# The sum of two product halves: on TensorE with a ScalarE copy in 43 of 78 list slots, in place of a VectorE addition

**Profile.** How to read it: one execution, slowest core, us unless ns; L and a number is a source line. 1 busy time by engine, 2 the same in 40 slices (tenths; PEclk the granted TensorE clock), 3 DMA queues, 4 the chain that set the end, 5 groups by cost and what they waited for, 6 DMA issues and landing times. The chain is left out here.

```text
span 526.9 us, 10057 instructions
## 1 busy us (share of the span) xinstructions
PE 402.4 (76%) x3128; PEld 327.9 (62%) x3128; DVE 355.9 (68%) x1148; ACT 255.4 (48%) x515; POOL 209.1 (40%) x268
## 2 busy tenths in 40 slices
PE   2442569999999976878988888886788799999820
PEld 1432368887888855656665656554477788888710
DVE  4888224546876858999999999666065654457836
ACT  2520135755556443766565665654445255555400
POOL 4457734573543301221223334032046457335522
PEclk9999979999999965999798989887699799999965
DMA  9513501113111017950000000000212111133131
GB/s 283 220 40 88 190 26 55 42 51 91 43 44 31 22 51 236 324 165 22 14 19 12 12 11 23 1 21 11 51 35 57 37 52 49 51 92 87 57 103 40
DMA packets 32690, 37.69 MB, mean 72 GB/s; under 512 B 4992, under 2 KB 27520, under 8 KB 32240
## 3 DMA queue, kind: packets, MB, share of 16 engines
q1 hardware_dynamic: 27632, 27.32, 17.4%
q0 software_dynamic: 4544, 9.35, 5.4%
q10 hardware_dynamic: 464, 0.38, 0.4%
HBM read 26.64 MB, written 20.36 MB: 89 GB/s over the span
## 5 line engine op out<-in xcount | busy, mean ns | idle before, releaser
L489 POOL DMA_INDIRECT expert_y<-stage x78 | 77.7, 996 | 120.5 <-DVE stage L1590 119.1
L1134 ACT ACTIVATE stage<-ps 128x512 f32<-128x512 f32 x78 | 46.6, 597 | 101.9 <-PE ps L710 90.2
L1692 DVE TENSOR_REDUCE mx<-ps 128x4 f32<-128x1024 f32 x64 | 77.5, 1214 | 12.9 <-PE ps L816 12.6
L1582 DVE TENSOR_TENSOR ring_hi<-ps,ring_hi 128x512 fp32r<-128x512 f32 x78 | 53.8, 690 | 41.3 <-ACT ring_hi L1141 30.3
L1188 ACT ACTIVATE stage<-ps 128x1024 f32<-128x1024 f32 x64 | 65.4, 1022 | 27.3 <-PE ps L827 26.4
L733 PE MATMUL ps<-w_hl,ring_hi 128*128 x234 | 66.6, 353 | 0.8 <-DVE stage L1590 0.8
L1576 DVE TENSOR_TENSOR bx<-ps,bx 128x128 fp32r<-128x128 f32 x78 | 22.4, 287 | 65.8 <-ACT bx L1116 49.1
L734 PE MATMUL ps<-w_hl,ring_hi 128*128 x312 | 61.8, 239 | 0.0
L470 POOL DMA_INDIRECT sorted_x<-rows,place_at x32 | 31.8, 994 | 73.7 <-DVE place_at L1419 61.8
L734 PEld LDWEIGHTS ps<-w_hl,ring_hi 128*128 128x128 f32 x312 | 55.6, 196 | 0.0
L719 PE MATMUL ps<-const,stage 128*128 128x128 f32 x312 | 49.3, 282 | 8.0 <-DVE ring_hi L1582 6.2
(11 more groups left out here) (192 smaller groups left out, 1012.6 us busy)
## 6 DMA issues: line engine op xcount, KB each, us to landing
sorted_x<-fill SPq DMA_DIRECT2D x8, 1096.5 KB, 17.0
stage<-sorted_x SPq DMA_DIRECT2D x78, 64.5 KB
stage<-w SPq DMA_DIRECT2D x16, 256.0 KB, 6.8
y_got<-expert_y SPq DMA_DIRECT2D x24, 128.0 KB, 2.4
expert_y<-stage POOLq DMA_INDIRECT x78, 2.3
x_tok<-x SPq DMA_DIRECT2D x4, 256.0 KB, 5.2
sorted_x<-rows,place_at POOLq DMA_INDIRECT x64
stage<-sel SPq DMA_DIRECT2D x1, 1024.0 KB
```

The source lines that it names most:

```text
L489: gp.indirect_dma_start(expert_y, bass.IndirectOffsetOnAxis(ap=x_rows[:, n % XB, D:D + 1].bitcast(U32), axis=0), y_rows[:, n % YB, :], Non ...
L1134: act.activation(g_full[:, s, :], ps[:, H_BANK, :], ACT.Gelu).then_inc(g_done, 1)
L1582: vec.tensor_tensor(bg_lo[:, s, :, :].rearrange("p c n -> p (c n)"), ps[:, G_BANK, :], bg_hi[:, s, :, :].rearrange("p c n -> p (c n)").bit ...
L1692: vec.tensor_reduce(mx[:, t, :].rearrange("p (r g j) -> p r j g", r=2, g=2)[:, pair, 2 * jp:2 * jp + 2, :], ps[:, at:at + 2, :].rearrange( ...
```

**Timings so far.**

| what | value |
|---|---|
| time, median of 3 runs (lowest, highest) | 532.92 us (528.33, 535.31) |
| the profiled execution: its own time, its span | 528.67 us, 526.9 us |
| busy: PE, DVE, ACT, POOL | 402.4, 355.9, 255.4, 209.1 us |
| the addition on DVE (L1590), 78 times | 414 ns each |
| a 128x128 copy on ACT out of the same memory (L1116), at 436.38 us | 0.27 us |
| PE matmuls in the 13 us from 97, 123, 406, 432, 471 and 484 us | 89, 83, 54, 88, 79, 86 |
| DVE busy in the same stretches | 7.37, 9.56, 8.71, 6.27, 11.12, 9.99 us |
| granted clock in the same stretches | 1.00, 1.00, 0.61, 1.00, 1.00, 1.00 |

**Reference program.**

```python
x = x + 0.5 * ffn(layernorm(x))
x = x + attention(layernorm(x))
x = x + 0.5 * ffn(layernorm(x))

def ffn(x):                       # D = 128, H = 512, E = 8
    logits = x @ Wg + bg
    top2_vals, top2_idx = top_k(logits, 2)
    combine = scatter(softmax(top2_vals), top2_idx)        # (tokens, E)
    h = gelu(einsum('btd,edh->bteh', x, W1) + b1)
    y = einsum('bteh,ehd->bted', h, W2) + b2
    return layer_norm(x + einsum('bted,bte->btd', y, combine)) * gamma + beta
```

**Modification.** In 43 of the 78 slots (slots 21 to 38 of the first list, 0 to 12 and 27 to 38 of the second), the high activations no longer multiply `[w_hi | w_lo]` in one matmul of 256 columns into two halves of the bank; they multiply `w_hi` and `w_lo` in two matmuls of 128 columns that add into one half. The bank then holds the finished sum. ACT copies it to `y_rows`, behind its copy of the high gelu part, and DVE does nothing for it. In the other 35 slots all stays as it was.

```diff
+def summed_on_pe(n):
+    phase, i = n // SLOTS, n % SLOTS
+    return i >= 21 if phase == 0 else i < EARLY[1] or i >= 27      # EARLY[1] is 13
...
 # PE, down(n, e)
-                    if c < CH - 1:
+                    if summed_on_pe(n):
+                        w_lo = w2_hl[:, bass.ds(e, 1), c, 1, :].rearrange("p a n -> p (a n)")
+                        pe.matmul(one, bg_hi[:, s, c, :], w_hi, start=(c == 0), stop=False, skip_group_check=True)
+                        pe.matmul(one, bg_hi[:, s, c, :], w_lo, start=False, stop=False, skip_group_check=True)
+                    elif c < CH - 1:
                         pe.matmul(both, bg_hi[:, s, c, :], w, start=(c == 0), stop=False, skip_group_check=True)
                     pe.matmul(one, bg_lo[:, s, c, :], w_hi, start=False, stop=False, skip_group_check=True)
-                pe.matmul(one, pick_r[:, n % PB, :], b_rows[:, HID:HID + D], start=False, stop=False,
-                          skip_group_check=True)
+                bias = pe.matmul(one, pick_r[:, n % PB, :], b_rows[:, HID:HID + D], start=False,
+                                 stop=summed_on_pe(n), skip_group_check=True)
+                if summed_on_pe(n):
+                    bias.then_inc(y_filled, 1)
+                    return
                 pe.matmul(both, bg_hi[:, s, CH - 1, :], w, start=False, stop=True, skip_group_check=True)\
                     .then_inc(y_filled, 1)
...
 # ACT
+            def y_copy(n):
+                act.wait_ge(y_filled, n + 1)
+                if n >= YB:
+                    act.wait_ge(y_scattered[n % YB], 16 * (n // YB))
+                act.activation(y_rows[:, n % YB, :], ps[:, Y_BANK, 0:D], ACT.Copy).then_inc(y_done, 1)
...
-                for s in range(SLOTS + 1):
+                for s in range(SLOTS + 2):
...
-                    if s >= 1:
+                    if 1 <= s <= SLOTS:
                         g_high(n0 + s - 1)
+                    if s >= 2 and summed_on_pe(n0 + s - 2):
+                        y_copy(n0 + s - 2)
...
 # DVE
-                    if s >= 2:
+                    if s >= 2 and not summed_on_pe(n0 + s - 2):
                         y_out(n0 + s - 2)
```

**Forecast.** PE was taken to set the pace in the lists: 19.4 us of added steps, less 4.4 from DVE, 3.6 absorbed in early slots and 2 more, gave +9 us, 542 us, between 534 and 550 us 8 times in 10.

**Outcome.** Change in run time: +0.87%.

The kernel takes 534.31 us after the change (529.18 to 539.81, 15 runs), 529.18 us before it (526.04 to 535.31, 15 runs): ratio 1.0087, 95% interval 1.0056 to 1.0119, or 4.6 us slower. The medians themselves differ by 5.1 us; differences to the kernel before are given by the ratio throughout, unless the text says otherwise. The profiled execution took 529.97 us, one of the shortest, and its span is 528.2 us. It lies only 1.3 us over the one of before, for a reason that has nothing to do with the change: its list was 2.8 us ahead before the first changed slot (iteration 23 of the first list began at 124.87 us against 127.66).

The account below looks back on a forecast made before the run.

Parts of the forecast that it names:

- The price of a step: On PE, splitting a 256-column matmul adds a 0.11 us step: four per slot, 0.45 us, 19 us in 43 slots.
- The way to the faster side: 128-column pairs at 0.06 us a step add 10 us; some fifteen guest slots fall from 3.0 to 2.6 us; about 531 us.
- The early slots absorb 3.6 us of steps: Second list's start: waits go beyond DVE, so about eight of 13 slots absorb their 0.45 us each, 3.6 us.
- gaps of issue and the earlier scatter take 2 more: A further 2 us taken off for gaps that the waits call issue and for the rows' earlier scatter.
- VectorE gives back 4.4 us: Guest slots ending both lists: PE's waits for DVE of 1.9, 1.7 and 0.8 us can be won back, 4.4 us.
- The sum: Whole kernel: 19.4 - 4.4 - 3.6 = +11 us, less 2 us more, comes to +9 us.
- The copy on ScalarE costs nothing: In each changed slot about 0.27 us goes on ACT, which waits for PE there anyway, so it costs nothing.

**Why the prediction was too slow by half: direction right, two terms mis-sized.**

The main cause: the second product of a changed slot takes thirteen matmul steps instead of nine, 0.45 us more on PE. At the end of the first list, where PE is full with guests of its own (busy 31.0 of 31.5 us before), hardly anything absorbs it. Nine iterations there went from 31.5 to 34.2 us, and with just the last twelve slots of that list put back to the old form the kernel took 530.54 us against 534.31 with the whole change and about 529 before. In the other stretches gain and cost nearly cancel.

- **The base.** The forecast of 542 us stood on 532.92 us, the median of three runs; fifteen runs of the same kernel gave 529.18. Of the 7.7 us between 542 and the measured 534.31 this is 3.7. The rest is in the change itself, forecast at +9 us (9.4 before rounding) and measured at +4.6 (5.1 by the medians).
- **The price of a step was right, at the full clock.** It was forecast that a split matmul costs a whole step of 0.11 us, whatever its width. At a granted clock of 1.00 thirteen loads took 1.45 us after the change, and with nine matmuls of only 128 columns an iteration took 2.52 us, as with four of the nine at 256. The Trainium skill, "TensorE: Matmul & The Clock Gate", section "LDWEIGHTS (loading the stationary operand)", puts a weight load at its columns over 1.2 in ns; an estimate by it is 107 ns for 128 columns. The trace agrees at the full clock, taken from load to load (0.11 us; the duration noted for one load is 0.19 us). At a granted clock of 0.50 it was 0.21 us from load to load, thirteen in 2.77 us against nine in 1.92, and part of the early slots of the second list ran there. The forecast had this clock among its numbers (0.61 from 406 to 419 us) and priced the steps there as everywhere.
- **The way to the faster side failed at that step.** It was on record that the time could be 531 us if a 128-column step took 0.06 us. It took 0.11. The rest of it was half right: guest iterations of 3.1 to 3.4 us at the end of the second list did fall, to 2.9.
- **The early slots absorb 3.6 us of steps, gaps of issue and the earlier scatter take 2 more: mis-sized, and wrongly placed.** Of 19.4 us in steps 5.6 were forecast to vanish. With the steps alone, VectorE still adding, the kernel was 10.7 us slower (ratio 1.0202), so 8.7 vanished. The early slots absorbed none of them on balance: iterations 0 to 15 of the second list went from 56.9 to 62.7 us, 5.8 us for 13 x 0.45 = 5.9, with the granted clock down from 0.88 to 0.85. The end of the second list absorbed most (26.2 to 27.6 us, 1.4 us for nine iterations worth 4.1): in part of the iterations PE had stood waiting for VectorE's guests. In each fourth iteration it stands where its registers are loaded: in four iterations without guests the steps, worth 1.8 us, added only 1.22. And an iteration on PE's own pace takes 2.50 to 2.60 us before and 2.93 to 2.95 after, so that the steps add a little less than 0.45 even there.
- **VectorE gives back 4.4 us: too small, and none of it in the early slots.** The number was taken from the matmuls' waits for VectorE at the ends of the two lists. It left out idle time of the weight loads put down to "issue", such as the 0.92 us at 491.30 us, during which VectorE was working off a guest. The relief alone (the old steps, ScalarE copying half of the bank) made the kernel 7.1 us faster (ratio 0.9866); taken from steps alone to the whole change it is 10.7 - 4.6 = 6.1 us. By stages of one profile each, the same relief takes 4.8 us from the kernel before and 8.1 us from the one with the steps, 6.6 of these in iterations 0 to 15 of the second list (62.73 to 56.16 us). So the early slots, forecast at 5.9 - 3.6 = +2.3 us, came out at -0.7. One reason is seen there: by program order the addition made VectorE wait 0.60 us for the end of PE's second product, in front of the guest that works out the list's schedule, and from subtraction to guest it was 1.63 us before, 0.61 after; PE then did not stand the 2.9 us it had stood. How much of the 6.6 us is this, and how much the clock (0.85 with the steps alone, 0.90 after the change), no run separates.
- **The sum.** By the ratios 3.1 us more of the steps vanished and 1.7 us more relief came than forecast: together 4.8 us, the distance from +9.4 to the +4.6 measured. The two runs behind the split are known only to about 3.6 us each, so the split is rough.
- **The copy on ScalarE costs nothing: right as far as tested.** It waited 22 us for PE in all, and yet moving the same copy to VectorE made the kernel no faster (538.49 us against 534.31, with overlapping intervals). What it is worth to single slots was not taken apart.

What stays open is some 2 us. The four guest stretches of the two lists give 2.7 us of the 4.6; the rest lies in the last `down`s, in attention and at the end. The stretch between the lists scatters from 196.6 to 204.8 us among the profiled runs, the longest at a granted clock of 0.81 where the others had 0.83 to 0.87. The difference of 2.7 us between nine matmuls with four of them wide and nine narrow matmuls lies outside the four stretches too (128.2 and 127.9 us in sum), and was not followed.

**What to carry to other kernels.**

In a chain of small matmuls, each with a weight load of its own, count loads and not columns as long as the columns are few: going from 256 to 128 columns saved nothing, and splitting one matmul in two doubled its cost. (At 512 columns, as in the first product, the loads stood 0.23 us apart.) An operation that reads another engine's result stands in program order before what follows it, so its price on its engine is its duration plus any wait; moving it to an engine that waits there anyway can be worth more than its busy time. Choose slots for such a trade one by one, from the distance between iteration starts: only those stretched over PE's own pace can pay for added PE steps. And look at the granted clock of a stretch before pricing steps in it.

**What the runs showed of the hardware that was not expected.**

A weight load of 128x128 fp32r and its matmul repeat every 0.11 us at a granted clock of 1.00, with 128 as with 256 columns, and every 0.21 us at 0.50. The Trainium skill, "TensorE: Matmul & The Clock Gate", section "Back-to-back issue gap", gives about 81 ns for a sustained stream of pairs with 128 columns; here it was 111 to 113 ns at a granted clock of 1.00, and the measurement decides. Loading four numbers into PE's registers takes 1.0 us in its sequencer (median 997 ns). In the iteration looked at, the weight loads stood idle for 0.59 us where this load stands in the program, and for 0.33 us with a `down` longer by 0.45 us; that the load causes it was not tested.
